# Gathers of a graph layer written out, with row numbers read from the resident table

**Profile.** One profiled execution on the slowest core, in us unless ns is written; L12 is line 12 of the kernel. 1 busy time (PEld: TensorE's weight loads), 2 busy tenths in 40 slices (PEclk: granted clock), 3 DMA queues, 4 the chain that ended last, 5 costly groups with the idle time before them and its releaser, 6 DMA issues. The chain is left out here.

```text
span 5573.0 us, 95773 instructions
## 1 busy us (share of the span) xinstructions
PE 4065.3 (73%) x21956; PEld 3367.6 (60%) x21957; DVE 3070.1 (55%) x7543; ACT 2243.0 (40%) x4904; POOL 2977.3 (53%) x3202
## 2 busy tenths in 40 slices
PE   6888828769997777766767677766667666776588
PEld 4555517668885666656666566665666656666465
DVE  5555576552224555555555555555555555555634
ACT  2111136522223444444444444444444444444311
POOL 3666619623333666646666466664666646666142
PEclk9999959979998999989999899998999989999689
DMA  6676738536554444434444344443444434444332
GB/s 204 210 212 212 209 95 226 154 123 181 178 178 135 125 127 128 127 106 126 128 127 128 107 125 128 130 127 108 126 129 128 127 107 126 130 127 128 104 120 81
DMA packets 391899, 780.01 MB, mean 140 GB/s; under 512 B 175132, under 2 KB 232080, under 8 KB 374567
## 3 DMA queue, kind: packets, MB, share of 16 engines
q1 hardware_dynamic: 244049, 401.10, 23.2%
q0 software_dynamic: 136704, 358.82, 23.0%
q10 hardware_dynamic: 11094, 19.50, 1.3%
HBM read 666.39 MB, written 114.48 MB: 140 GB/s over the span
## 5 line engine op out<-in xcount | busy, mean ns | idle before, releaser
L2172 POOL DMA_INDIRECT g_g<-xl_rows,g_idx x1664 | 1593.0, 957 | 988.5 <-issue 435.6
L2208 PE MATMUL g_b<-g_we,g_ea 128*128 128x256 f32 x4160 | 1218.2, 418 | 867.1 <-DVE g_msg L2303 652.0
L2208 PEld LDWEIGHTS g_b<-g_we,g_ea 128*128 128x128 f32 x4160 | 751.8, 201 | 1065.5 <-DVE g_msg L2303 750.5
L2221 PEld LDWEIGHTS g_b<-g_onehot,g_msg 128*128 128x128 f32 x8320 | 1149.8, 203 | 195.7 <-DVE agg L2324 76.2
L2221 PE MATMUL g_b<-g_onehot,g_msg 128*128 128x128 f32 x8320 | 1183.0, 288 | 83.4 <-ACT g_msg L2285 35.0
L2324 DVE TENSOR_TENSOR agg<-agg,g_b 128x256 f32 x2080 | 871.4, 419 | 585.0 <-issue 214.0
L2285 ACT ACTIVATE g_msg<-g_msg 128x512 f32<-128x512 f32 x1040 | 652.9, 628 | 1102.7 <-DVE g_msg L2303 817.2
L2303 DVE TENSOR_TENSOR g_msg<-g_g,g_b 128x512 f32<-128x512 f32 x1040 | 713.0, 686 | 679.3 <-DMA g_g<-xl_rows,g_idx 301.7
L2172 POOL DMA_INDIRECT g_g<-xl_table,g_idx x416 | 396.8, 954 | 292.2 <-issue 111.2
L546 PE MATMUL sc_pe_h<-ae_h_rows,sc_onehot 128*128 x1664 | 463.8, 426 | 108.3 <-DVE sc_prod L651 103.5
L2265 ACT ACTIVATE g_away<-iota_row,dst_rel 128x128 f32<-128x128 f32 x1040 | 406.2, 391 | 329.5 <-DMA g_g<-xl_table,g_idx 224.4
(11 more groups left out here) (322 smaller groups left out, 3965.4 us busy)
## 6 DMA issues: line engine op xcount, KB each, us to landing
g_ea<-in_ea SPq DMA_DIRECT2D x260, 512.0 KB
ex_w<-in_f_w SPq DMA_DIRECT2D x80, 1024.0 KB
e_rows<-sc_g SPq DMA_DIRECT2D x52, 1088.0 KB
at_g<-e_rows SPq DMA_DIRECT2D x104, 544.0 KB, 4.6
g_g<-xl_rows,g_idx POOLq DMA_INDIRECT x1664
sc_rel<-rel_row ACTq DMA_DIRECT2D x52, 256.0 KB
xl_rows<-g_rows SPq DMA_DIRECT2D x20, 640.0 KB, 3.3
sc_g<-h_table,sc_idx POOLq DMA_INDIRECT x416
```

The lines of the kernel that those rows point to most:

```text
L2172: nc.gpsimd.indirect_dma_start(out=g.g[:, j, 0:width], out_offset=None, in_=table[:, :], in_offset=bass.IndirectOffsetOnAxis(ap=g.idx[:, q ...
L2208: last = nc.tensor.matmul(ep[u % EB][:, i * D:(i + 1) * D], g.ea[:, q, (at + i) * P:(at + i + 1) * P], g.we[:], start=True, stop=True)
L2221: last = nc.tensor.matmul(ps[u % (SB // 2)][:, at:at + P], g.msg[:, j, b * P:(b + 1) * P], g.onehot[:, j, :], start=True, stop=True)
```

**Old kernel.**

| what | before |
| --- | --- |
| time, median of 3 | 4963.84 us (4962.71 to 4965.28) |
| span of the profiled execution | 5573.0 us |
| PE busy | 4065.3 us (73%) |
| DVE busy | 3070.1 us (55%) |
| ACT busy | 2243.0 us (40%) |
| POOL busy | 2977.3 us (53%), 3202 instructions |
| gathers L2172 | 2080, 1593.0 us (layers 1 to 4) and 396.8 us (layer 0) busy |

**Task.**

```
for l in range(5):
    xl = h @ W[l] + b[l]
    ee = edge_attr @ We[l] + be[l]
    msg = norm * relu(xl[row] + ee)          # one gathered row of 256 numbers for each edge
    agg = zeros_like(xl).at[col].add(msg)
    conv = agg + relu(xl + root[l]) / deg[:, None]
    ... batch norm, relu, residual -> h
```

**Patch.** The gathers read their column of row numbers straight from `src_all`. The buffer `idx`, the copies into it, their semaphore `numbered` and the waits for it go. The loop of GpSimd over the 25 later bodies is written out, so that all 416 gathers of a layer are straight code with constant waits. In layer 0 the wait for `kept` (weights taken out of the gathered rows before these are overwritten) stays, with the same meaning. The loops of the other engines stay as they are.

```diff
-def number_half(k, it, q):
-    nc, g = k.nc, k.gl
-    nc.vector.tensor_copy(g.idx[:, q, :], k.src_all[:, bass.ds(it * BODY + q * HALF, HALF)]).then_inc(g.numbered, 1)
...
-            for q in range(2):
-                number_half(k, 0, q)
...
-        def gather(u):
-            for j in (2 * u, 2 * u + 1):
-                q = j // HALF
+        def gather(n):
+            for t in (2 * n, 2 * n + 1):
+                j = t % BODY
                 nc.gpsimd.indirect_dma_start(
                     out=g.g[:, j, 0:width], out_offset=None, in_=table[:, :],
-                    in_offset=bass.IndirectOffsetOnAxis(ap=g.idx[:, q, j % HALF:j % HALF + 1], axis=0)
+                    in_offset=bass.IndirectOffsetOnAxis(ap=k.src_all[:, t:t + 1], axis=0)
                 ).then_inc(g.src_in[j], 16)

-        for u in range(BODY // 2):
-            if u % (HALF // 2) == 0:
-                pool.wait_ge(g.numbered, l * (2 * ITERS) + u // (HALF // 2) + 1)
-                pool.sem_inc(g.begun, 1)
-            if u >= WINDOW:
-                pool.wait_ge(g.summed, 2 * (u - WINDOW + 1) + BODY)
-                pool.sem_inc(g.begun, 1)
-            gather(u)
-        with pool.Fori(1, ITERS) as it:
-            for u in range(BODY // 2):
-                if u % (HALF // 2) == 0:
-                    pool.wait_ge(g.numbered, it * 2 + l * (2 * ITERS) + u // (HALF // 2) + 1)
-
-                pool.wait_ge(g.summed, it * BODY + 2 * (u - WINDOW + 1) + BODY)
-                if opening and u % (HALF // 2) == 0:
-                    pool.wait_ge(g.kept, it * 2 - 1 + u // (HALF // 2))
-                pool.sem_inc(g.begun, 1)
-                gather(u)
+        for n in range(ET // 2):
+            if n >= WINDOW:
+                pool.wait_ge(g.summed, 2 * (n - WINDOW + 1) + BODY)
+            if opening and n >= BODY // 2 and n % (HALF // 2) == 0:
+                pool.wait_ge(g.kept, (n - BODY // 2) // (HALF // 2) + 1)
+            pool.sem_inc(g.begun, 1)
+            gather(n)
...
-                if u % (HALF // 2) == HALF // 2 - 1:
-                    number_half(k, it + 1, u // (HALF // 2))
-                    if opening:
-                        keep_half(it, u // (HALF // 2))
+                if opening and u % (HALF // 2) == HALF // 2 - 1:
+                    keep_half(it, u // (HALF // 2))
```

More of the change, by code:

```diff
@@ L2387, in __init__ @@
         self.start = sb("start", [P, K, P])
-        self.idx, self.ea = sb("idx", [P, 2, HALF], I32), sb("ea", [P, 2, HALF * P])
+        self.ea = sb("ea", [P, 2, HALF * P])
         self.g, self.msg = sb("g", [P, BODY, XROW]), sb("msg", [P, BODY, D])
@@ L2398, in __init__ @@
         self.stored = [sem(f"stored{i}") for i in range(2)]
-        self.numbered = sem("numbered")
         self.ea_in = [sem(f"ea_in{i}") for i in range(2)]
```

**Forecast.** GpSimd's gathers and the round trip through sums were taken to set the pace. Turns (39 us) and copies (11 us) made 50 us, counted as 35 us for longer waits: 4929 us, 0.7% faster, range 4880 to 4975 us.

**Outcome.** The kernel needs nearly the same time, 0.2% less.

| what | before | after |
| --- | --- | --- |
| time, median of 14 runs each | 4964.79 us (4960.39 to 4971.79) | 4957.69 us (4946.91 to 4963.60) |
| ratio | | 0.998, 95% interval 0.9972 to 0.9987 |
| span of the profiled execution | 5573.0 us; 4985.0 us in a second trace | 4948.0 us |
| POOL busy | 2977.3 us; 2961.2 us in the second trace | 2962.2 us |
| DVE busy | 3070.1 us; 3037.4 us in the second trace | 3018.5 us |

The change makes the kernel 0.2% faster, 7 us by the medians, where 35 us were forecast. These rows of the page after answer to the group of gathers in the earlier trace rows and to the queues in the earlier trace rows: one group by line (busy, mean ns, idle before, releasers) and the two instruction queues (packets, MB).

The account below looks back on a forecast made before the run.

Parts of the forecast that it names:

- The turn of GpSimd's loop: GpSimd's gather loop, edge stage: each turn costs about 0.3 us; 130 turns in five layers, some 39 us, are saved.
- The round trip from gather to sum: Edge stage: gather to message to sum and back to the next window sets the pace together with the gathers.
- The copies: VectorE: 260 copies of 166 ns, 43 us, go; a quarter, 11 us, counts because VectorE is idle nearly half the time.
- the wait for the copied numbers: GpSimd's wait for row numbers copied by VectorE never ends last, so removing it is worth nothing.
- Part of the loop's gain comes back as a longer wait: GpSimd waits longer for sums once the loop's cost goes, so 35 us is counted in place of 50 us.
- The strongest way to the other side: Straight code arrives late: 2.2 us gap every 32 gathers, 143 us, less 35 us: 5072 us; slower by over 0.2%: 0.14.

**Why the prediction was wrong.**

The kernel became 0.2% faster because VectorE's small copies of row numbers are gone. With the gathers written out and the copies put back it took as long as before (ratio 1.0001, 0.9993 to 1.0010), so writing out the loop, the larger part of the edit, is worth nothing by itself. With the loop kept and the copies gone it had the gain (0.9976, 0.9965 to 0.9987); 4 to 5 of its 12 us come from the other rows that this run gathered, and the rest agrees with the 7 us of the change.

Which of a body's two copies costs was tested with more copies, not by taking out one. Four copies more in the middle of each body cost nothing (0.9973 of the kernel before); the same four at its end took 48 us more, 12 us for one copy a body. These copies had no semaphore and nobody waited for them, so it is VectorE's time that costs. At the end VectorE is late: the next three message adds do not wait for gathered rows, so the delay goes on to the sums that GpSimd's gathers wait for. One copy pushes the next instruction back by 0.07 us, and 130 bodies make about 9 us; 7 us were measured. That the delay arrives as idle time ahead of the gathers is seen for the four copies (57.6 us of 61.7 us between the two traces); for the single copy it is inferred.

**The turn of GpSimd's loop, priced at 0.3 us, 39 us in all: wrong, and this is the step that failed.** It is 0. In a second trace of the kernel before, the idle time ahead of the first gather of a later body is 0.30 us at 122 of 125 places and 0.31 us at three, the same as between any two gathers. The price came from five turns of a trace whose span, 5573 us, was 12% over the kernel's time. Even in that trace 19 of the 125 places show 0.30 us, which a cost of the turn itself would not allow. What slowed that execution is not known; in it 274 gaps between gathers are over 1.5 us, and 19 in the second trace, at 4985 us. (A layer of 26 bodies has 25 such places, so the count is 125 and not 130.)

**That trace could have been doubted before.** Its later layers start 694 us apart, five of them 3470 us. That leaves 2100 us for the rest. If only the layers were stretched, the time of 4964 us has room for 573 us a layer; if everything was stretched alike, for 618 us. But 416 gathers at the 1.55 us that the prediction read take 645 us (its own rows, 242.8 us for 154 gathers, give 1.58 us). So either the 1.55 us did not hold in the timed runs, or the rest of the program was stretched far more than the layers; in the second trace layers 1 to 3 take 596 to 597 us each. The 0.95 and 0.30 us of work and issue are equal in both traces, 520 us for 416 gathers.

**The round trip from gather to sum sets the pace together with the gathers: half right.** The gathers' own 1.25 us set it, 20.0 us of the 20.5 to 20.8 us of a body in layers 1 to 4. The wait for sums is the small rest. With a window of six steps in place of four it vanished: 20.05 us a body and 2.3% less than the kernel before.

**The copies, priced at a quarter of 43 us, 11 us: right in size, and by luck.** The quarter was a guess from VectorE's idle time. By the runs with more copies the one in the middle costs nothing, and the one at the end its delay of 0.07 us, not its 0.166 us. Four more copies in the middle left the time at 0.9973 of the kernel before; the same four at the end took it to 1.0064. The forecast of the wait for the copied numbers, worth nothing, was not tested by itself.

**Part of the loop's gain comes back as a longer wait, 15 us: no case for it,** as there was no gain of the loop. That the measured 4957.69 us lies between the forecast bounds of 4880 and 4975 us is no support for the sum, as 39 of its 50 us are for the turns.

**The strongest way to the other side, straight code that is not there in time: it did not happen.** The queue for instructions carried 0.49 MB in place of 0.26 MB, and with the window of six steps the straight code ran with no idle time over 0.31 us but for the starts of layers. The Trainium skill, "Runtime: NRT & Kernel Launch", section "Instruction fetch mechanics", says that an engine's instructions are streamed in blocks while the present one runs, with the crossing mostly hidden, and that a taken branch can force a fetch, one reason why kernels prefer unrolling. The runs agree with the first. For this loop of 16 gathers they show nothing of the second: 0.30 us at a turn, and no gain from writing it out (ratio 1.0001).

**What to carry to other kernels.**

Before gaps of a trace are priced, compare its span with the kernel's time; where they differ by several per cent, take a second trace, trust durations of instructions before idle times, and check that the stretches fit into the time. Here the gathers lasted 957 and 948 ns on average in the two traces of one kernel and VectorE's message adds 686 and 685 ns, while the idle time ahead of the gathers in layers 1 to 4 was 988.5 and 612.7 us. When an experiment changes what is gathered, check that the rows land as before: here one padded gather a layer made up 4 to 5 of 12 us. Where one engine's issue sets the pace, an instruction on another engine costs what it delays the release that this engine waits for: the same four copies cost nothing in the middle of the body and 48 us at its end. And the wait that a window of buffers leaves, until a buffer is free again, may be worth far more than what lengthens it: two steps more of window gave 2.1% where the copies gave 0.2%.

**What the runs showed of the hardware.**

An indirect gather of 128 rows of 1 KB occupies GpSimd for 0.95 us and is followed by 0.30 us of issue, whatever waits, copies and register arithmetic stand between, as long as no wait holds; its rows land 2.7 to 4.7 us after issue (median 2.9 us after, 3.2 us in the second trace of before, one layer each). A layer's last gather, 123 of whose 128 rows are one and the same padding row, landed after 3.5 to 3.8 us; with rows of the first body in its place it took 2.7 to 2.8 us. The Trainium skill, "Perfetto Trace Analysis", section "DMA Instruction — SWDGE (GPSIMD)", says that the instruction's interval ends when the descriptors have been made and not when data has moved; the trace agrees, with 0.95 us against about 3 us.

A hardware loop's turn on GpSimd took no time of its own at 120 turns and five entries: 0.30 or 0.31 us of idle time, as between any two gathers. A copy of 128x8 numbers on VectorE lasted 0.16 us but put the next, independent instruction off by 0.07 us, and four of them by 0.31 us.
